# Attention with the value products of two steps together, four score banks and three single banks for maxima, and with the first kernel's loads in another order

## What was changed

In the attention, the value products of steps g-1 and g are issued together after odd steps; even steps have scores and pieces alone. The score banks go from 3 to 4, the banks for maxima from 2 of 1,024 columns to 3 of 512, and each piece is one matmul and one reading of up to 512 columns. GpSimd adds steps 1 to 1, 4, 7 and 10 of a block (by its number of key blocks) in place of 1 to 0, 2, 6 and 10, also where a step is partly masked, and TensorE sums the rest. The first step of every block now goes to `prob_sum`.

Outside the attention: the first x comes as 4 loads with a semaphore each, the shared down weights are loaded in two parts, the first of them earlier, and the second x is loaded later. Each of an expert's loads waits for the one before it. The slots' gather is later, and the combine stage has a ring of 4 instead of 2 for its split input.

```diff
-                load_x(0)
+                for t in range(TB):
+                    sp.dma_start(xs[:, t, :], xt[t]).then_inc(x_first[t], 16)
...
+                        if i == 0 and g == 1:
+                            load_down(0, 4)
...
                     if i == 0:
-                        load_down()
+                        load_down(4, SC)
                     load_xr(TB * i)
                     load_xr(TB * i + 1)
+                    if i == 0:
+                        store_xn(0)
+                        load_x(1)
...
-            SC_BANKS = 3
+            SC_BANKS, X_BANKS = 4, 3
...
-            p_prep = pb("p_prep", [P, 2, 2 * QB])
+            p_prep = pb("p_prep", [P, X_BANKS, QB])
...
-                if full(g) and head_of_block(g):
+                if head_of_block(g):
                     continue
...
+            LAST_UNIT = len(BLOCKS) - NQB
+            ADDED_UP_TO = (1, 4, 7, 10)
+
+            def by_gpsimd(g):
+
+                _, qb, kt = place(g)
+                return 0 < kt <= ADDED_UP_TO[qb] - (block_of(g) == LAST_UNIT)
+
             ADDED_BY, adds = {}, 0
             for g in range(NG):
-                if full(g) and full(g + 1) and not head_of_block(g):
+                if by_gpsimd(g):
...
                 for h_ in range(HG):
...
+                    for qt in range(4):
+                        out_ += [("full", b, h_, qt, c) for c in range(qb)]
+                        out_.append(("diagonal", b, h_, qt, qb))
                 return out_ + [("fin", b)]
...
+            def summed_apart(b):
+
+                return [g for g in range(block_start(b) + 1, block_start(b + 1)) if g not in ADDED_BY]
...
             def layout(g):
...
-                out_ = gap[0] + next_[0:1] + gap[1] + next_[1:2] + gap[2] + next_[2:3] + [("weigh", g)]
-                if g > 1 and end_of_block(g - 1):
-                    out_.append(("sums", block_of(g - 1)))
+                if g % 2 == 0:
+                    return next_[0:2] + gap[0] + next_[2:3] + gap[1] + next_[3:4] + gap[2]
+                out_ = next_[0:1] + gap[0] + next_[1:2] + gap[1] + next_[2:3] + gap[2] + next_[3:4]
+                out_ += [("weigh", g - 1), ("weigh", g)]
+                if g > 2 and end_of_block(g - 2):
+                    out_.append(("sums", block_of(g - 2)))
...
-                    pool.tensor_tensor(prob_sum[:, b % 2], prob_sum[:, b % 2], probs_of(g), ALU.add
+                    total, q0 = prob_sum[:, b % 2], q_first(g)
+                    pool.tensor_tensor(total[:, :, q0:QB], total[:, :, q0:QB], probs_of(g)[:, :, q0:QB], ALU.add
...
+                    if kind == "full":
                         dve.tensor_reduce(chunk_max[:, b % 2, at:at + 1], bank, AX.X, ALU.max).then_inc(x_read, 1)
-                    elif kind == "edge":
-                        cols = QB + P * (qt + 1)
+                    else:
+                        cols = P * (qt + 1)
                         dve.tensor_tensor_reduce(
...
-                    wait(pe, x_read, n - 1)
...
+                    wait(pe, x_read, n - X_BANKS + 1)
+                    cols = QB if kind == "full" else P * (qt + 1)
+                    pe.matmul(p_prep[:, n % X_BANKS, 0:cols], queries(b)[0:KROWS, h_, qt * P:(qt + 1) * P],
+                              keys(u)[0:KROWS, c * QB:c * QB + cols], start=True, stop=True).then_inc(x_made, 1)
...
+                for n, (dst, src) in enumerate(pieces):
+                    if e > 1:
+                        sp.wait_ge(landed, 16 * (W_DMAS * (e // 2) + n) + e % 2)
+                    sp.dma_start(dst, src).then_inc(landed, 16)
...
-            at_h, at_l = sb("at_h", [P, 2, GROUPS, P], F32R), sb("at_l", [P, 2, GROUPS, P], F32R)
+            at_h, at_l = sb("at_h", [P, IN_RING, GROUPS, P], F32R), sb("at_l", [P, IN_RING, GROUPS, P], F32R)
```

More of the change, by code:

```diff
@@ L178, in layer_kernel @@
             x_loaded, ln_step, xn_done, xn_stored = sem("x_loaded"), sem("ln_step"), sem("xn_done"), sem("xn_stored")
+            x_first = [sem(f"x_first{t}") for t in range(TB)]
             xT_done, xTh_done, xTl_done = sem("xT_done"), sem("xTh_done"), sem("xTl_done")
@@ L242, in _, with load_down @@
                                       ((LAST_GU + S_REST, GU), sw_up[rows, FULL * P:HS])])
-                def load_down():
-                    for c in range(0, SC, 2):
+                def load_down(first, end):
+                    for c in range(first, end, 2):
                         parts = [((0, D), sw_down[c * P:(c + 1) * P, :])]
@@ L264, in store_y @@
                     sp.dma_start(y_t[t], y_sb[:, t % 2]).then_inc(y_stored[t % 2], 16)
-                store_xn(0)
-                load_x(1)
                 for i in range(BATCHES):
@@ L468, in statistics @@
                 def statistics(i, t):
-                    if t == 0:
-                        dve.wait_ge(x_loaded, 16 * (i + 1))
+                    if i == 0:
+                        dve.wait_ge(x_first[t], 16)
+                    elif t == 0:
+                        dve.wait_ge(x_loaded, 16 * i)
                     dve.bn_stats(stats[:, t, :], xs[:, t, :]).then_inc(ln_step, 1)
@@ L842, in layer_kernel @@
             inv_T = sb("inv_T", [P, QB // DH])
-            mask = sb("masked_tail", [P, 2 * QB])
-            masked_scores = sb("masked_scores", [P, 2, 2 * QB])
+            mask = sb("masked_tail", [P, QB])
+            masked_scores = sb("masked_scores", [P, 4, QB])
             ones = sb("ones_v", [P, DH])
-            chunk_max = sb("chunk_max", [P, 2, 4 * HG * 2])
+            chunk_max = sb("chunk_max", [P, 2, 4 * HG * NQB])
             max_pair = sb("max_pair", [P, 2, 4 * HG, 2])
@@ L947, in pieces_of @@
             def pieces_of(b):
-                u, qb = BLOCKS[b]
+                _, qb = BLOCKS[b]
                 out_ = []
                 for h_ in range(HG):
[L952 to L957, removed]
+                    for qt in range(4):
+                        out_ += [("full", b, h_, qt, c) for c in range(qb)]
+                        out_.append(("diagonal", b, h_, qt, qb))
                 return out_ + [("fin", b)]
@@ L963, in vector_time, with summed_columns @@
                     return 0.6
[L964 to L969, removed]
+                kind, qt = a[0], a[3]
+                if kind == "full":
+                    return (QB + 149) / 960
+                return (P * (qt + 1) + 230) / 960
+            def summed_apart(b):
+                return [g for g in range(block_start(b) + 1, block_start(b + 1)) if g not in ADDED_BY]
+            def summed_columns(b):
+                return QB + sum(QB - q_first(g) for g in summed_apart(b))
             def main_time(g):
                 cols = QB - q_first(g)
-                t = HG * cols / 2400 + 4 * cols / 2400 + 0.3
-                return t + (3.5 if end_of_block(g) else 0.0)
+                t = HG * cols / 2400 + 4 * cols / 2400 + 0.2
+                return t + (summed_columns(block_of(g)) * 4 / 2400 if end_of_block(g) else 0.0)
             ATOMS = [a for b in range(len(BLOCKS)) for a in pieces_of(b)]
@@ L1029, in layout @@
             def layout(g):
-                mine = BESIDE[g]
+                mine = [("piece", a) for a in BESIDE[g]]
+                next_ = [("scores", h_) for h_ in range(HG)] if g + 1 < NG else []
                 cut = [len(mine) * j // 3 for j in range(4)]
-                gap = [[("piece", a) for a in mine[cut[j]:cut[j + 1]]] for j in range(3)]
-                next_ = [("scores", h_) for h_ in range(HG)] if g + 1 < NG else [("none", 0)] * HG
-                out_ = gap[0] + next_[0:1] + gap[1] + next_[1:2] + gap[2] + next_[2:3] + [("weigh", g)]
-                if g > 1 and end_of_block(g - 1):
-                    out_.append(("sums", block_of(g - 1)))
+                gap = [mine[cut[j]:cut[j + 1]] for j in range(3)]
+                if g % 2 == 0:
[4 more added lines that the diff above has]
+                    out_.append(("sums", block_of(g - 2)))
                 if g + 1 == NG:
                     out_.append(("sums", block_of(g)))
-                out_ += next_[3:4]
-                return [x for x in out_ if x[0] != "none"]
+                return out_
             TURN, turn = {}, 0
@@ L1065, in layer_kernel @@
             assert all(done_at[b] < block_start(b) - 1 for b in range(1, len(BLOCKS)))
-            LAST_UNIT = len(BLOCKS) - NQB
             def attention_sync(sp):
@@ L1134, in attention_gpsimd @@
                 pool.wait_ge(mask_set, 1)
-                pool.affine_select(out=mask[:, 2 * QB - P:2 * QB], in_=mask[:, 2 * QB - P:2 * QB], pattern=[[-1, P]],
+                pool.affine_select(out=mask[:, QB - P:QB], in_=mask[:, QB - P:QB], pattern=[[-1, P]],
                                    compare_op=ALU.is_ge, fill=MASKED, base=0, channel_multiplier=1
@@ L1171, in attention_gpsimd @@
                                                 choice[:, c, t, :], None).then_inc(scattered, 16)
```

(78 more changed lines are left out.)

## The computation

```python
x = L0_attn_x                                  # (2, 2048, 512)
xn = _layernorm(x, axis=-1)
x = x + attn(xn, Wq, bq, Wk, bk, Wv, bv, Wo, bo) + ffn(xn, gate_w, w_gate, ...)

# attn
scores = jnp.einsum('bqkgd,bskd->bkgqs', Qg, K) / scale      # Qg: 2 x 8 heads, K: 2 heads
scores = jnp.where(causal, -jnp.inf, scores)
attn = jax.nn.softmax(scores, axis=-1)
out = jnp.einsum('bkgqs,bskd->bqkgd', attn, V).reshape(Bx, Tx, C)
return out @ Wo + bo

# ffn: top 2 of 8 experts (H = 352), and a shared expert (704)
g = silu(jnp.einsum('td,edh->teh', x, w_gate)) * jnp.einsum('td,edh->teh', x, w_up)
routed = jnp.einsum('teh,ehd,te->td', g, w_down, comb)
shared = silu(x @ sw_gate) * (x @ sw_up) @ sw_down
```

## Where the time went without the edit

| what | number |
|---|---|
| median of 3 runs | 2,287.49 us (2,284.86 to 2,289.85) |
| the profiled execution, its span | 2,284.61 us, 2,282.8 us |
| busy over the span: PE, DVE, ACT, POOL | 95%, 64%, 54%, 49% |
| first matmul starts, after a wait for the norm | 12.8 us |
| wait of the first part's matmuls (L727) for the weights of `act_g` | 8.0 us, once |
| combine stage, 2190 to 2270 us: DMA share, GB/s | 0.94, 282 |
| maximum of 1,024 columns by DVE (L1231), mean | 1,216 ns, 256 times |
| masked maximum of 512 columns by DVE (L1241), mean | 686 ns |
| score matmul (L1340), mean of all shapes | 402 to 405 ns |
| running sum by POOL (L1150), mean | 4,587 ns, 144 times |

### Its profile

One profiled execution on the slowest core, in us unless ns is written; L12 is line 12 of the kernel. 1 busy time (PEld: TensorE's weight loads), 2 busy tenths in 40 slices (PEclk: granted clock), 3 DMA queues, 4 the chain that ended last, 5 costly groups with the idle time before them and its releaser, 6 DMA issues.

```text
span 2282.8 us, 37426 instructions
## 1 busy us (share of the span) xinstructions
PE 2173.5 (95%) x12572; PEld 1533.2 (67%) x12572; DVE 1470.8 (64%) x2788; ACT 1243.6 (54%) x2341; POOL 1112.3 (49%) x491
## 2 busy tenths in 40 slices
PE   5999999998899999999999999999888999999989
PEld 4877777776555555555555555555457999999967
DVE  4333333236777666667666766766348999999954
ACT  3222222221356565556646565566567999999932
POOL 2222121112157487585848768478833555545510
PEclk9999999998799999999999999999999999999999
DMA  7223332342401102111030101001048444444478
GB/s 221 100 92 102 102 106 79 115 125 56 98 20 38 39 20 52 29 29 38 21 70 20 39 20 38 11 6 46 19 146 230 79 77 79 77 79 78 78 200 261
DMA packets 117630, 178.91 MB, mean 78 GB/s; under 512 B 22880, under 2 KB 47456, under 8 KB 117120
## 3 DMA queue, kind: packets, MB, share of 16 engines
q1 hardware_dynamic: 94448, 130.61, 20.1%
q0 software_dynamic: 18448, 38.24, 9.5%
q10 hardware_dynamic: 4608, 8.39, 1.0%
HBM read 104.95 MB, written 71.70 MB: 77 GB/s over the span
## 4 chain that ended last, share of the span: by engine, by line
PE 62%; DVE 6%; POOL 3%; DMA 3%; SPq 1%; issue 1%; ACT 0%; ACTq 0%; POOLq 0%; DVEq 0%
PE p_sc L1340 12%; PE p_o L1355 11%; PE p_prep L1317 10%; PE p_yr L1650 6%; PE p_gr L1637 5%; PE p_ur L1637 5%; PE p_a L1719 4%; PE p_prep L1371 4%; POOL prob_sum L1150 2%; DVE chunk_max L1231 2%; DVE masked_scores L1234 2%; DMA weights<-in_L_ffn_w_down 2%; PE p_sc L1343 1%; PE p_xr L1484 1%; DVE masked_scores L1241 1%
## 5 line engine op out<-in xcount | busy, mean ns | idle before, releaser
L1150 POOL TENSOR_TENSOR prob_sum<-prob_sum,probs 128x2048 f32<-128x2048 f32 x144 | 660.6, 4587 | 322.5 <-ACT probs L1198 311.0
L1198 ACT ACTIVATE probs<-p_sc 128x512 f32<-128x512 f32 (+3 forms) x1184 | 566.1, 531 | 449.4 <-PE p_sc L1340 249.5
L1231 DVE TENSOR_REDUCE chunk_max<-p_prep 128x1 f32<-128x1024 f32 x256 | 304.4, 1216 | 86.5 <-PE p_prep L1317 86.3
L1234 DVE CUSTOM_DVE_ANT_0 masked_scores<-p_prep,masked_tail 128x640 f32<-128x640 f32 (+3 forms) x256 | 253.2, 1019 | 95.0 <-PE p_prep L1317 94.9
L1355 PE MATMUL p_o<-probs,v_all 128*32 128x512 f32 (+3 forms) x2368 | 276.3, 539 | 0.4 <-ACT probs L1198 0.4
L1500 POOL DMA_INDIRECT y_scratch<-ye,slot_token_and_weight x71 | 138.2, 1947 | 237.9 <-ACT ye L1574 237.9
L1584 DVE TENSOR_TENSOR gu_lr<-weights,gu_hr 128x704 fp32r<-128x704 f32 x284 | 240.5, 888 | 12.5 <-ACT gu_hr L1529 8.2
L1340 PE MATMUL p_sc<-q_rest,k_early 98*128 98x512 f32 (+3 forms) x608 | 224.2, 402 | 2.9 <-DMA q_rest<-max_T 2.9
L1340 PE MATMUL p_sc<-q_rest,k_other 98*128 98x512 f32 (+3 forms) x608 | 221.3, 405 | 2.1 <-ACT probs L1198 1.4
L1529 ACT ACTIVATE gu_hr<-weights 128x704 fp32r x284 | 208.2, 784 | 12.1 <-issue 4.6
L1317 PE MATMUL p_prep<-k_early,q_rest 96*128 96x512 f32 (+2 forms) x608 | 190.5, 398 | 23.2 <-DVE chunk_max L1231 12.0
(11 more groups left out here) (214 smaller groups left out, 4321.2 us busy)
## 6 DMA issues: line engine op xcount, KB each, us to landing
q_rest<-q_columns_scratch SPq DMA_DIRECT2D x84, 256.0 KB, 4.6
xs<-in_L_attn_x SPq DMA_DIRECT2D x8, 1024.0 KB, 8.0
xn_scratch<-xn SPq DMA_DIRECT2D x8, 1024.0 KB, 5.5
q_columns_scratch<-qT_h SPq DMA_DIRECT2D x32, 256.0 KB, 2.0
q_columns_scratch<-qT_l SPq DMA_DIRECT2D x32, 256.0 KB, 2.0
xr<-in_L_attn_x SPq DMA_DIRECT2D x32, 256.0 KB, 2.9
y_scratch<-y_sb SPq DMA_DIRECT2D x32, 256.0 KB, 2.0
attention_scratch<-o_sb SPq DMA_DIRECT2D x32, 256.0 KB, 5.0
```

What stands on the lines that cost most here:

```text
L1150: pool.tensor_tensor(prob_sum[:, b % 2], prob_sum[:, b % 2], probs_of(g), ALU.add).then_inc(added, 1)
L1198: act.activation(probs_of(g)[:, h_, q0:QB], p_sc[:, n % SC_BANKS, q0:QB], ACT.Exp, scale=SCALE).then_inc(exp_done, 1)
L1231: dve.tensor_reduce(chunk_max[:, b % 2, at:at + 1], bank, AX.X, ALU.max).then_inc(x_read, 1)
L1234: dve.tensor_tensor_reduce(out=masked_scores[:, n % 2, 0:cols], in0=bank[:, 0:cols], in1=mask[:, 2 * QB - cols:2 * QB], scale=1.0, scalar= ...
```

## Measured

Change in run time: -0.31%.

The kernel with the change takes 2,282.82 us (median of 19 runs, 2,272.79 to 2,292.63), the kernel before 2,287.99 us (median of 19). The ratio is 0.9969, with a 95% interval of 0.9956 to 0.9982: faster by 0.3%, where 2.9% (2,222 us) was forecast. The profiled execution of the kernel after is one of the longer ones (2,289.53 us, span 2,287.8), 5.0 us more than that of before.

A forecast was written before the change was run, and what follows sets the result against it. TensorE was taken to bound the attention, which decides the time. 2,287 - 38 - 32 - 8 - 2 + 20 gave about 2,227 us, put at 2,222 with a fourth score bank; range 2,170 to 2,275.

The forecast's parts named there:

- TensorE bounds the attention: Attention, about 600 to 1,690 us: TensorE is the bound, busy for 977 of 1,020 us.
- 38 us from half of the switches between value products and scores: Attention, TensorE: 160 of 320 switches go, at about 0.24 us each, saving 38 us.
- 32 us from the sums: Attention: GpSimd adds more steps, so 1,920 columns less go through TensorE per unit; 4.0 us in each of 8 units.
- 100 us more work for VectorE, 140 more for GpSimd, and for that 20 us of waits: Attention: both engines get more work but stay below about 1,010 us, near 840 and 930; added waits cost 20 us.
- The way to slower: Attention: VectorE and GpSimd become the bound, TensorE waits over 100 us more, about 2,310 us; chance of slower 0.13.
- Single banks cost: Attention: VectorE reads single banks, 160 operations a unit instead of 128, some 100 us more work.
- The fourth score bank eases some waits: Attention: a fourth score bank eases some waits, taking the forecast from about 2,227 to 2,222 us.
- 8 us from the start: Start: earlier down weights and split first load give back some of TensorE's 12.8 and 8.0 us waits, say 8 us.
- 2 us from the combine stage's ring: Combine stage: with its DMA 94% busy at 282 GB/s, the deeper ring gives about 2 us.

## Afterwards

### Why the prediction was wrong

Forecast were 2,222 us, within 2,170 to 2,275; it took 2,282.82, 0.3% less than the 2,287.99 of before.

**The main cause.** The change made TensorE's work in the attention shorter, as forecast: with VectorE reading only half of each unmasked maxima bank, the stage took 1,016.0 us, against 1,107.2 before the change. But the changed kernel took 1,116.0, as it lost the gain at the three banks that hold the scores for the row maxima. TensorE writes these scores in its own order between the other matmuls, and each needs a bank that VectorE has read. In the 1.9 us of two steps' value products no scores are written. In one such pair of the trace VectorE finishes the last of the three banks and stands idle for 1.78 us, and afterwards TensorE meets it bank by bank. The waits of the weight loads ahead of these matmuls grew from 79 to 164 us. With one bank moved from the scores to the maxima, and no operation added or taken away, the kernel took 2,213.35 us in place of 2,282.82, and those waits were 76 us. That run is the proof: 69 us hung on the depth of this queue.

Point by point:

- *TensorE bounds the attention.* Right for the kernel before: with 204 us of VectorE's readings left out it got only 19 us faster. Wrong for the kernel after: with 202 us left out that one got 94 us faster. The forecast saw that VectorE came close to the bound, but put 20 us on it.
- *38 us from half of the switches between value products and scores.* The mechanism is there, and larger. A pair takes 1.85 us from its start to the next score matmul, where two single products took twice 1.00, and about 0.24 us at its edges is saved too. That is about 0.4 us a pair, by estimate 62 us in 160 if all were like this one. But the kernel with the value products put back after each step, and everything else as changed, took 2,290.64 us: only 8 us of it reached the time, some 15 at the same clock.
- *32 us from the sums, as GpSimd adds more steps.* The matmuls that add up probabilities were busy for 121 us before (95.5 for the steps, 25.9 for the running sum) and 97 after (63.6 and 33.7): 24 us less, somewhat under the forecast.
- *100 us more work for VectorE, 140 more for GpSimd, and for that 20 us of waits.* This is the step that failed, and the term is mis-sized: the waits ahead of the maxima matmuls grew by 85 us. The work itself was no larger than forecast. GpSimd's adds went from 660.6 to 792.6 us. VectorE's readings went from 697 to 771 us, 74 more; the forecast counted 128 readings a unit before the change, where the trace has 96 (768 in all, 1,280 after). From 620 to 1640 us VectorE was busy for 710 of 1,020 us and GpSimd for 843. These shares below the bound were read as slack, and the depth of the queue between VectorE and TensorE was left out: with four banks in it the same work fitted, with three it did not. GpSimd's adds are not in it: from 620 to 1640 us the matmuls show no wait for the running sum any more, where there were 5.7 us before, and the run with four banks has all its adds.
- *The way to slower: VectorE and GpSimd become the bound behind single banks, and TensorE waits over 100 us more.* This came nearer to what happened than the forecast's own sum, with its single banks and 85 us of waits. But neither engine was full, and of the two TensorE waited for VectorE alone.
- *Single banks cost, since they give VectorE more work.* That is not enough. With two banks of 1,024 columns as before, and so 76 us less work for VectorE, the kernel took 2,269.25 us, and TensorE still waited 122 us. Four single banks hold as many columns as two double ones, and were 56 us faster, with the longer work: how many pieces can be under way mattered more than VectorE's time for them. A likely reason, which no run separates, is that a double bank comes back only when all of it has been read. Both of these kernels have three score banks, so those are not the difference.
- *The fourth score bank eases some waits.* It did, by 28 us (7 us of waits for ScalarE's exponentials with four score banks, 36 with three, both with pairs); its place among the maxima was worth 88 us of waits. The change took that bank from the maxima, which had four in two pairs: from the queue that needed it more.
- *8 us from the start.* Right in direction: the stage up to the first exponential became 14.6 us shorter. The wait of 8.0 us for the down weights is gone. The split first load gave nothing: the first matmul started at 12.8 us before and at 12.9 after.
- *2 us from the combine stage's ring.* Wrong in direction. The stage took 110.3 us in place of 97.7, and with its old order put back 99.3 us; the whole kernel then took 2,274.19 us, 8.6 less. The ring of four was given to the split input, but not to the load behind it. VectorE makes the split of tile t+3 ahead of the sum of tile t, the load of tile t+3 waits for the sum of tile t-2, and so two tiles take one load's 4.2 us and all that hangs on it, 6.56 us in all, where one tile took 2.72 before.

So, by these estimates, the attention got 85 us of waits for some 86 us of saved work (62 and 24). In the profiled executions the stages came out as -14.6 us at the start, +8.8 in the attention, -1.8 in the experts and +12.6 at the end. That execution of the changed kernel is one of the longer ones, at a mean clock of 0.974 where the one of before had 0.984; the medians differ by 5.2 us the other way.

The Trainium skill, "Trainium Kernel Development and Optimization", Best Practices, says to judge the distance to the bound by the MFU (the work done as a share of what TensorE could do at its peak) and the busy share of the weight loads and not by that of the matmuls, and that regular bubbles can mean that SBUF or PSUM ran out. The trace agrees: from 620 to 1640 us the matmul row rose from 977 to 988 us of 1,020 with fewer matmuls in it, and the waits stood mostly in the row of the weight loads. From 700 to 1500 us, at a granted clock of 1.00 in both, the weight loads of the changed kernel were busy for 434 us with three banks for maxima and for 464 with four; the matmul row had 775 and 792.

The Trainium skill, "TensorEngine Tiling (Array Packing)", Key Properties, says that a change of tiling mode drains TensorE. The trace agrees with it: the value products of one step in four column groups took 1.00 us to the next score matmul, two steps' together 1.85, 0.15 less than twice the one.

### What to carry to other kernels

When a change makes the bounding engine issue longer runs of one kind of work, look at every queue that it feeds in between: the banks must hold enough work for the reader until the engine comes back to that queue. Here three readings of 0.69 us, some 2.1 us, stood against 3.1 us from the last piece ahead of the pair to the first behind it. When banks are short, compare what one is worth in each queue: the fourth bank was worth 28 us of waits at the scores and 88 at the maxima. Shares of busy time do not show this; two engines at 70% and 97% still waited for each other.

Read the waits of the weight loads beside those of the matmuls before calling TensorE busy, and leave out those that lie under matmuls still running. A deeper ring at one stage of a pipeline helps only if the load ahead of it may run as far ahead too; otherwise the in-order engine waits earlier for the same data.

### What the runs showed of the hardware

The granted clock was lower at the start of the attention. From 545 to 700 us it was 0.87 in the kernel before, 0.74 in the kernel after and 0.80 with the fourth bank for maxima; from 560 to 580 us it was 0.50 both before and after, which is the lower level, 1.2 of 2.4 GHz. It fell where TensorE had stood idle for 3.9 us at the first piece: in the kernel before it was 1.00 up to 555 us, the first piece came at 557.8, and from 560 us on it was 0.50; in the kernel after it was 0.97 from 540 to 545 us, the first piece came at 545.6, and from 545 us on it was 0.50. What kept it low for longer after the change was not separated: from 545 to 700 us the weight loads waited 34 us for VectorE's maxima, where it was 26 before.

Over the 19 runs of the changed kernel the time goes with the mean clock, from 2,272.79 us at 0.982 to 2,292.63 at 0.971; their median clock was 0.978. Runs of the kernel before beside the other kernels had 0.979 to 0.984. At 0.982 that kernel took 2,283.74 to 2,288.18 us (three runs), the changed one 2,272.79 and 2,275.33: at the same clock the change gives 8 to 15 us, and by the medians 5. Whether the waits cost the changed kernel its clock was not separated.
